# A new opening stage for an attention and mixture-of-experts kernel, and six more filler matmuls near its end

## The chip, the cores and the metric

The kernel runs on the 8 cores of one Trainium2 chip, one batch element on each core, with no traffic between cores. The time is the device time of the slowest core in microseconds (us). Each core has TensorE (matmul, PE in the profile), VectorE (DVE), ScalarE (ACT), GpSimd (POOL) and SyncE (SP, which here only issues transfers). Each engine takes its own instructions in order, and they wait for each other through semaphores.

## The reference

For each batch element: 256 tokens `x` of width 128 attend to 1601 context rows plus themselves, with 16 heads of width 64; then a feed-forward part with 2 shared and 16 routed units of width 128, two experts chosen for each token.

```python
lat = layer_norm(layernorm(x), ln2) * (1 + cond) + cond
kv_in = concatenate(layer_norm(ctx, ln1), lat)          # 1601 + 256 rows
q, k, v = lat @ Wq.T, split(kv_in @ Wkv.T)              # 16 heads of 64
x = x + softmax(q @ k.T / 8) @ v @ Wo.T
n = layernorm(x)
x = x + sum_of_two_chosen_experts(n) + shared_expert(n)  # silu(gate) * up, then down
```

## The kernel before

Keys and values are never formed. The key weights are multiplied into the queries, and the value and output weights into one matrix for each head, so that scores and values both run against the normalised rows themselves. Heads go in 8 pairs (`PAIRS`), rows in 15 tiles of up to 128 (`KT`: 2 of tokens, 13 of context), so the main loop has 120 steps (`NT`). In a step PE computes the scores of tile n+3 (`scores`, 3 matmuls of 512 columns, since each operand is split in a high and a low fp32r part) and adds the values of tile n (`values`, 3 more). ACT takes the exponential twice (`exps`: into `p` and into `p_hi`), POOL forms the low part (`p_lo`), and PE needs it for `values`. There are 3 score banks (`SBANKS`), so `scores(n)` waits for `exps(n - 3)`.

**The opening.** Ahead of the loop, in this order: `x` and the context rows arrive; their mean and variance are taken on DVE, the power -0.5 on POOL; the latent rows (`lat`) are turned; keys and queries of pair 0 are formed and multiplied (`weigh`, result `g_hi` and `g_lo`); rows are normalised (ACT and DVE), turned by PE (`turn_rows`) and copied by ACT into `cols_hi` and `cols_in`; 16 products of `g_hi` and `cols_hi` (`maxima`) are reduced by DVE (`maximum`, L797) to a bound that `shift` subtracts inside the scores. Between them PE forms the value matrices (`value_weights`, 8 parts here, L1066 and L1069). `keep_busy` issues matmuls on a tile of ones (`filler`), whose results nobody reads. The first `scores` matmul of the loop (L1047 on `score`) waits for `shift`.

**The feed-forward weights** (`units`, 18 units) are fetched by SP into space that the opening has left: eight late units over `wo_t`, `wv` and `wq_raw` (`late_raw`), the first five over `rows_in` (`first_raw`), then the next five. ACT and POOL split them inside the loop at fixed steps (`SPLIT_STEPS`): unit 0 at pair 1, step 3, right behind `exps(21)`. `split_high(0)` on ACT first waits until the first five have landed:

```python
if u < READY and u % BATCH == 0:
    act.wait_ge(weights_in, 16 * (u // BATCH + 1))
```

SP issues these transfers in the order of its program, and its waits are part of that order:

```python
sp.wait_ge(value_copied, VALUE_PARTS)
sp.wait_ge(wq_split, 1)
sp.dma_start(late_raw[:, :, :], a["units"][:, READY:UNITS, :]).then_inc(late_in, 16)
sp.wait_ge(cols_split, COL_CHUNKS)
sp.wait_ge(rows_split, len(GROUPS))
```

`wq_split` is raised by POOL when it has formed `wq_lo`, the low part of the query weights; `wq_raw` may be overwritten only then.

Of the kernel before, what the change touches and what calls it, by code (L numbers as in the profile page):

```python
# [53 lines left out]
MAXW = COLS // 4 // 2 * 2  # L54
MAXR = -(-(SC - 3 * MAXW) // 2) * 2
# [20 lines left out]
DVE_ROWS = [range(LATS + 3, LATS + FULL // 2), range(LATS + FULL // 2, KT - 4)]  # L76
# [3 lines left out]
BUSY = (10, 8, 6, 7)  # L80
# [44 lines left out]
FIRST = [("lat",), ("wk", 0, 0), ("wk", 1, 0), ("q", 0), ("g", 0, 0), ("g", 0, 1)]  # L125
# [25 lines left out]
def build(nc, a, out):  # L151
    ctx = ExitStack()
    with ctx:
# [46 lines left out]
        vec_t = sb("vec_t", [P, 5])  # L200
# [34 lines left out]
        last_part = sb("last_part", [P, D])  # L235

# [37 lines left out]
        vec_in = sem("vec_in")  # L274
        first_wk_in = sem("first_wk_in")
        first_wq_in = sem("first_wq_in")
        wk_in = sem("wk_in")
        wq_in = sem("wq_in")
        value_in = sem("value_in")
# [19 lines left out]
        dve_rows = sem("dve_rows")  # L299
        act_rows = sem("act_rows")  # L300
        lat_high = sem("lat_high")
        lat_done = sem("lat_done")
        wq_high = sem("wq_high")
# [70 lines left out]
        def value_bank(j):  # L374

            return (o_ps[:, 1, :], score[:, SBANKS - 1, :])[j % 2 if j < 2 * VALUE_PARTS else 0]
# [4 lines left out]
        def _(sp):  # L381
# [6 lines left out]
            sp.dma_start(wv[:, :, :], a["wv"]).then_inc(value_in, 16)  # L388
            sp.dma_start(wo_t[:, :, :], a["wo_t"]).then_inc(value_in, 16)
# [5 lines left out]
            sp.wait_ge(wq_split, 1)  # L395
# [13 lines left out]
        def _(pool):  # L409
# [7 lines left out]
                                    pattern=[[-1, P]], channel_multiplier=1)  # L417
            nc.gpsimd.memset(wk[0][0][:, :, 0:1].bitcast(F32), 0.0)
            nc.gpsimd.memset(wk[0][1][:, :, 0:1].bitcast(F32), 0.0).then_inc(consts_done, 1)
            link = [0]  # L420
# [13 lines left out]
            pool.wait_ge(vec_in, 16)  # L434
# [6 lines left out]
            nc.gpsimd.tensor_scalar(q_affine[:, 1:2], lat_b[:], Q_SCALE, None, ALU.mult).then_inc(affine_done, 1)  # L441


            for h, (lo, hi) in enumerate(CTX_HALVES):
# [3 lines left out]
                if h == 0:  # L448

                    pool.wait_ge(rows_ready, 1)  # L450
                    nc.gpsimd.tensor_copy(rows_in[:, 0:LATS, 1:D], normed2[:, :, 1:D]).then_inc(token_rows, 1)


            chain(nc.gpsimd.tensor_scalar(t2[:], ident[:], lat_w[:], None, ALU.mult))
            chain(nc.gpsimd.tensor_scalar(t2[0:1, 1:P], minus_one[:].to_broadcast([1, D - 1]), lat_w[0:1, :], None, ALU.mult))
            nc.gpsimd.tensor_copy(t2[:, 0:1], lat_b[:]).then_inc(t2_done, 1)

            for e in range(E):
                nc.gpsimd.memset(expert_no[:, :, e], float(e))
            nc.gpsimd.memset(weight[:], 0.0)  # L460
            nc.gpsimd.memset(inverse_e[:], float(np.exp(-1.0)))
            pool.sem_inc(lows_done, R32)


            pool.wait_ge(others_wq_high, 1)
            nc.gpsimd.tensor_tensor(wq_lo[:, P:], wq_raw[:, P:], wq_hi[:, P:].bitcast(F32), ALU.subtract).then_inc(wq_split, 1)
# [6 lines left out]
            for g, (lo, hi) in enumerate(GROUPS):  # L473
# [7 lines left out]

# [8 lines left out]
            for n in range(NT):  # L490
                if n not in LATE_LOWS:
# [4 lines left out]
                                            ALU.subtract).then_inc(lows_done, 1)  # L496
                at = ((n - LEAD) // KT, (n - LEAD) % KT)
# [23 lines left out]
        def _(act):  # L521
            act.dma_start(vec_t[:, :], a["vec_t"]).then_inc(vec_in, 16)

            act.dma_start(wk_t[:, 0:P], a["wk_t"][:, 0:P]).then_inc(first_wk_in, 16)
            act.dma_start(wq_raw[:, 0:P], a["wq_t"][:, 0:P]).then_inc(first_wq_in, 16)
# [12 lines left out]
            def value_weights_out(j):  # L538

                act.wait_ge(value_multiplied, j + 1)  # L540
# [16 lines left out]
            def queries_high(p):  # L557
                take(("q", p), lambda m: [(q_hi[rows, SX * h:SX * h + SX], m[HEAD[h], 0:SX]) for h in range(2) for rows in HEAD], q_hi_done)

            def weighed_high(p):  # L560
                for s in range(2):
                    take(("g", p, s), lambda m: [(g_hi[p % 2][:, s, :], m)], g_hi_done)

# [25 lines left out]
            def beside(u):  # L589
# [4 lines left out]
                elif u[0] == "g" and u[2] == 1:  # L594
                    weighed_high(u[1])

# [8 lines left out]
            def fold(t, w, bias, signal):  # L605

                chain(nc.scalar.activation(t[:], ident[:], ACT.Copy, scale=w))
                chain(nc.scalar.activation(t[0:1, 1:P], minus_one[:].to_broadcast([1, D - 1]), ACT.Copy, scale=w[0:1, :]))
                nc.scalar.activation(t[:, 0:1], bias, ACT.Copy).then_inc(signal, 1)

# [8 lines left out]
            act.wait_ge(vec_in, 16)  # L619
            act.wait_ge(consts_done, 1)  # L620
            fold(t1, vec_t[:, 1:2], vec_t[:, 2:3], t1_done)
            act.wait_ge(first_wq_in, 16)
            nc.scalar.activation(wq_hi[:, 0:P], wq_raw[:, 0:P], ACT.Copy).then_inc(wq_high, 1)
# [785 lines left out]
```

## Time and profile before

| | us |
|---|---|
| median of 3 runs | 299.64 (299.29 to 299.82) |
| the profiled execution, whole | 300.99 |
| its span on the slowest core (core 3), first to last instruction | 299.2 |
| spans of the eight cores | 295.7 to 299.2 |
| opening on core 3, until the first `scores` matmul | 34.4 |
| PE busy | 283.1 (95%) |

A row of the timeline gives the start, the duration, engine, line, operation, output and inputs, how many instructions it merges, and in brackets how long the engine was idle before it and what ended that. A matmul in full float32 shows as two records. All times below are of one profiled execution; unless a core is named they are of core 3.

### The profile page before, as it was taken

How to read it: one execution, taken by the hardware profiler on the slowest of the kernel's cores; microseconds unless marked ns; L12 is line 12 of the kernel's file. 1: busy time of each engine (PE TensorE's matmuls, PEld its weight loads, DVE VectorE, ACT ScalarE, POOL GpSimd, SP SyncE). 2: the span in 40 equal slices, each digit the busy share in tenths (PEclk: the TensorE clock that was granted, in tenths of full speed). 3: DMA queues.
4: the chain of work that ended last, by engine and by line, in shares of the span. 5: the costliest groups of instructions: out<-in, count | busy, mean ns of one | idle time of the engine just before them, and what ended most of it. 6: DMA issues, size and time to landing. Idle time of an engine off the chain costs nothing.

```text
span 299.2 us, 4472 instructions; the slowest of 8 cores (295.7 to 299.2 us)
## 1 busy us (share of the span) xinstructions
PE 283.1 (95%) x1467; PEld 231.8 (77%) x1467; DVE 195.9 (65%) x435; ACT 194.2 (65%) x392; POOL 203.6 (68%) x214
## 2 busy tenths in 40 slices
PE   6699899989999998999999999999999999978996
PEld 4476587758888886788888878887888788658995
DVE  3687875784578657875686578668657417347563
ACT  3695696548666855785677568756866797634552
POOL 3388396437787754978777877776888979713553
PEclk9999999999999999999999999999999999999887
DMA  7701710000000000300000000000000000000000
GB/s 167 243 2 43 231 70 2 0 0 0 2 0 0 3 1 0 97 37 0 2 1 0 0 3 0 0 3 0 0 2 0 0 3 0 1 0 0 3 2 18
DMA packets 2405, 7.02 MB, mean 23 GB/s; under 512 B 525, under 2 KB 1230, under 8 KB 2254
## 3 DMA queue, kind: packets, MB, share of 16 engines
q1 hardware_dynamic: 1806, 6.53, 7.4%
q10 hardware_dynamic: 576, 0.20, 0.3%
q8 instruction: 12, 0.20, 0.3%
q14 instruction: 11, 0.09, 0.1%
HBM read 6.60 MB, written 0.13 MB: 22 GB/s over the span
## 4 chain that ended last, share of the span: by engine, by line
PE 82%; DVE 6%; ACT 3%; DMA 3%; issue 3%; POOL 2%; ACTq 0%; DVEq 0%; POOLq 0%
PE score L1047 10%; PE score L1049 10%; PE score L1048 10%; PE o_ps L1047 9%; PE o_ps L1049 9%; PE o_ps L1048 9%; PE misc L1118 7%; DMA early<-in_wq_t 3%; PE misc L1181 2%; PE misc L1180 2%; PE o_ps L1069 2%; DVE part_max L797 1%; PE misc L1078 1%; PE misc L1047 1%; PE misc L1104 1%
## 5 line engine op out<-in xcount | busy, mean ns | idle before, releaser
L495 POOL TENSOR_TENSOR p_lo<-p,p_hi 128x512 fp32r<-128x512 f32 (+1 forms) x116 | 150.6, 1302 | 56.9 <-ACT p_hi L574 47.4
L573 ACT ACTIVATE p<-score 128x512 f32<-128x512 f32 (+1 forms) x120 | 72.3, 602 | 68.3 <-PE score L1049 68.0
L797 DVE TENSOR_REDUCE part_max<-misc 128x1 f32<-128x464 f32 (+1 forms) x128 | 76.4, 636 | 29.6 <-PE misc L1118 27.3
L574 ACT ACTIVATE p_hi<-score 128x512 fp32r<-128x512 f32 (+1 forms) x120 | 71.7, 598 | 0.0
L1047 PE MATMUL o_ps<-p_hi,keys_split 128*128 128x512 f32 (+1 forms) x120 | 49.0, 408 | 0.4 <-POOL p_lo L495 0.3
L1047 PE MATMUL score<-g_hi,keys_split 128*128 128x512 f32 (+1 forms) x120 | 47.8, 398 | 1.1 <-DVE g_hi L808 1.0
L1049 PE MATMUL score<-g_lo,keys_split 128*128 128x512 f32 (+1 forms) x120 | 47.4, 395 | 0.0
L1049 PE MATMUL o_ps<-p_lo,keys_split 128*128 128x512 f32 (+1 forms) x120 | 47.4, 395 | 0.0
L1048 PE MATMUL o_ps<-p_hi,keys_split 128*128 128x512 f32 (+1 forms) x120 | 47.2, 393 | 0.0
L1048 PE MATMUL score<-g_hi,keys_split 128*128 128x512 f32 (+1 forms) x120 | 47.2, 393 | 0.0
L1118 PE MATMUL misc<-keys_split,g_hi 128*128 128x464 f32 x96 | 34.2, 408 | 1.2 <-DVE projections L764 1.0
L1047 PEld LDWEIGHTS score<-g_hi,keys_split 128*128 128x128 f32 (+1 forms) x120 | 22.1, 184 | 7.0 <-issue 1.9
L1049 PEld LDWEIGHTS score<-g_lo,keys_split 128*128 128x128 f32 (+1 forms) x120 | 22.1, 184 | 6.0
L1048 PEld LDWEIGHTS score<-g_hi,keys_split 128*128 128x128 f32 (+1 forms) x120 | 22.2, 185 | 5.8
L1049 PEld LDWEIGHTS o_ps<-p_lo,keys_split 128*128 128x128 f32 (+1 forms) x120 | 22.5, 187 | 5.2
L1047 PEld LDWEIGHTS o_ps<-p_hi,keys_split 128*128 128x128 f32 (+1 forms) x120 | 22.6, 188 | 3.8 <-POOL p_lo L495 1.5
L1048 PEld LDWEIGHTS o_ps<-p_hi,keys_split 128*128 128x128 f32 (+1 forms) x120 | 22.7, 189 | 2.5 <-issue 0.2
L1118 PEld LDWEIGHTS misc<-keys_split,g_hi 128*128 128x128 f32 x96 | 17.7, 188 | 7.7 <-issue 1.7
L517 POOL TENSOR_TENSOR p_lo<-p,p_hi 128x256 fp32r<-128x256 f32 x17 | 12.3, 733 | 9.6 <-ACT p_hi L707 7.8
L764 DVE TENSOR_TENSOR g_lo<-misc,g_hi 128x512 fp32r<-128x512 f32 x16 | 10.3, 687 | 9.8 <-ACT g_hi L535 9.7
L1227 PE MATMUL o_ps<-filler 128*128 128x512 f32 x46 | 13.7, 443 | 1.4 <-DVE filler L855 1.4
L772 DVE CAST q_hi<-misc 64x256 fp32r<-64x256 f32 x28 | 11.8, 422 | 4.2 <-PE misc L1049 3.9
(231 smaller groups left out, 477.0 us busy)
## 6 DMA issues: line engine op xcount, KB each, us to landing
early<-in_units SPq DMA_DIRECT2D x2, 960.0 KB, 5.6
early<-in_units SPq DMA_DIRECT2D x1, 1536.0 KB, 7.5
early<-in_ctx SPq DMA_DIRECT2D x2, 384.0 KB, 5.7
early<-in_wv SPq DMA_DIRECT2D x1, 512.0 KB, 7.3
early<-in_wo_t SPq DMA_DIRECT2D x1, 512.0 KB, 9.3
early<-in_wk_t SPq DMA_DIRECT2D x1, 448.0 KB, 10.0
early<-in_wq_t SPq DMA_DIRECT2D x1, 448.0 KB, 10.5
x_in<-in_x SPq DMA_DIRECT2D x1, 128.0 KB, 2.2
```

The lines of the kernel that those rows point to most:

```text
L495: nc.gpsimd.tensor_tensor(p_lo[0:k, n % RP, :], p32[0:k, n % R32, :], p_hi[0:k, n % RP, :].bitcast(F32), ALU.subtract).then_inc(lows_done, 1)
L517: nc.gpsimd.tensor_tensor(hidden_lo[:, u % RH, :], hidden[:, u % RH, :], hidden_hi[:, u % RH, :].bitcast(F32), ALU.subtract).then_inc(low_ ...
L573: nc.scalar.activation(p32[0:k, n % R32, :], score[0:k, n % SBANKS, :], ACT.Exp)
L574: nc.scalar.activation(p_hi[0:k, n % RP, :], score[0:k, n % SBANKS, :], ACT.Exp).then_inc(exps_done, 1)
L764: ins = nc.vector.tensor_tensor(dst, src, hi.bitcast(F32), ALU.subtract)
L772: ins = nc.vector.tensor_copy(q_hi[rows, SX * h:SX * h + SX], misc[HEAD[h], i, 0:SX])
L797: nc.vector.tensor_reduce(part_max[:, j // 4, j % 4:j % 4 + 1], misc[:, i, 0:width], AX.X, ALU.max).then_inc(emptied[i], 1)
L1047: mm(dst, lo, x_hi, start=start, stop=False)
L1048: mm(dst, hi, x_hi, start=False, stop=False)
L1049: return mm(dst, hi, x_lo, start=False, stop=stop)
L1118: return mm(m[:, 0:MAXW], lhs(0), cols_hi[:, SX + MAXW * c:SX + MAXW * (c + 1)], start=True, stop=True)
L1227: mm(o_ps[:, bank, :], filler[:, 0:P], filler[:], start=True, stop=True)
```

## The change

- **Transfers.** Condition and norms, the first 128 columns of the key weights and of the query weights come in one transfer (`head`, 128x261) in place of three. `wv` and `wo_t` come in two halves each.
- **Pair 0.** Its keys, query and weighing run in plain float32 on one part, with no high and low split: `queries(0)` is one matmul for three, `first_weigh` four float32 matmuls of 64 rows for eight fp32r ones of 128.
- **Value products.** They are issued in turn on rows 0 to 63 and 64 to 127, into two banks, the first eight ahead of `turn_rows(0)`, the others after maxima 4 and 5. The last four value parts of this stage come in halves between maxima, the very last behind `shift(0)`.
- **Who does what.** The `t1` matrix moves to DVE, `t2k` to POOL, `t2` to ACT; five context rows are normalised by POOL. The 16 maxima go through the columns in another order, with 512 or 418 columns each; maxima 1 to 4 have a filler matmul ahead of them. The low parts of the rows, groups 1 to 3, and their high parts 2 and 3 move behind steps 0 to 7 of the main loop. ACT copies the query high part of pair 2 for DVE.
- **Query weights.** `wq_hi` and `wq_lo` are formed in two pieces: pairs 1 and 2 in the opening (ACT, POOL), pairs 3 to 7 in the loop (DVE at pair 1, step 1; POOL behind `p_lo` of step 21). SP waits for the second piece.
- **Near the end.** `WARM` gives 15 fillers in place of 9 ahead of the turning of the last outputs.

```diff
-WARM = (9, 4, 2)
+WARM = (15, 4, 2)
+POOL_ROWS = [range(LATS + 4, LATS + FULL // 2), range(LATS + FULL // 2, KT - 4)]
-BUSY = (10, 8, 6, 7)
+BUSY = (9, 2, 4, 2)
+OTHERS_WQ_LOW = KT + 6
+VALUE_PRODUCTS_AFTER = {4: range(0, 2), 5: range(2, 4)}
+PADDED = range(1, 5)
+EARLY_WQ = 3
+ROWS_LOW = {1: 2, 2: 5, 3: 7}
+ROWS_HIGH = {2: 1, 3: 2}
...
             sp.wait_ge(value_copied, VALUE_PARTS)
-            sp.wait_ge(wq_split, 1)
+            sp.wait_ge(wq_split, 2)
             sp.dma_start(late_raw[:, :, :], a["units"][:, READY:UNITS, :]).then_inc(late_in, 16)
...
-            act.dma_start(vec_t[:, :], a["vec_t"]).then_inc(vec_in, 16)
-
-            act.dma_start(wk_t[:, 0:P], a["wk_t"][:, 0:P]).then_inc(first_wk_in, 16)
-            act.dma_start(wq_raw[:, 0:P], a["wq_t"][:, 0:P]).then_inc(first_wq_in, 16)
+            act.dma_start(head[:, :], a["head"]).then_inc(head_in, 16)
...
+                if n == OTHERS_WQ_LOW:
+                    pool.wait_ge(others_wq_high, 2)
+                    nc.gpsimd.tensor_tensor(wq_lo[:, EARLY_WQ * P:], wq_raw[:, EARLY_WQ * P:], wq_hi[:, EARLY_WQ * P:].bitcast(F32),
+                                            ALU.subtract).then_inc(wq_split, 1)
...
+                    if p == 1 and k == 1:
+                        dve.wait_ge(wq_in, 16)
+                        nc.vector.tensor_copy(wq_hi[:, EARLY_WQ * P:], wq_raw[:, EARLY_WQ * P:]).then_inc(others_wq_high, 1)
...
+                for n in quarters:
+                    for o in range(2):
+                        ins = mm(value_bank(2 * g + o)[:, n * P:n * P + P], wv[HEAD[o], 4 * g + n, :], wo_t[HEAD[o], 4 * g + n, :], start=True, stop=True)
```

POOL in the middle of pair 1. The long row of `p_lo` ends with step 21; `first_split` is the low part of unit 0. Before:

```order
L495 TENSOR_TENSOR p_lo<-p,p_hi 128x512 [waits values_done,exps_done] x12
L495 TENSOR_TENSOR p_lo<-p,p_hi 65x512 [waits values_done,exps_done]
L495 TENSOR_TENSOR p_lo<-p,p_hi 128x512 [waits values_done,exps_done] x9
L501 TENSOR_TENSOR first_split<-early,first_split 128x384 [waits first_high]
L495 TENSOR_TENSOR p_lo<-p,p_hi 128x512 [waits values_done,exps_done]
```

And of the change, from the same place (steps 8 to 22):

```order
L519 TENSOR_TENSOR p_lo<-p,p_hi 128x512 [waits values_done,exps_done] x4
L519 TENSOR_TENSOR p_lo<-p,p_hi 65x512 [waits values_done,exps_done]
L519 TENSOR_TENSOR p_lo<-p,p_hi 128x512 [waits values_done,exps_done] x9
L526 TENSOR_TENSOR projections<-early,projections 128x640 [waits others_wq_high]
L532 TENSOR_TENSOR first_split<-early,first_split 128x384 [waits first_high]
L519 TENSOR_TENSOR p_lo<-p,p_hi 128x512 [waits values_done,exps_done]
```

The low part of the query weights of pairs 3 to 7 (128x640) stands between step 21 and unit 0; before, `wq_lo` was formed in the opening.

SP behind the opening's transfers, before and of the change (`early` holds `late_raw`, 128x3072, and `first_raw`, 128x1920):

```order
L392 DMA router_t<-in_router_t 128x16
L396 DMA early<-in_units 128x3072 [waits wq_split,value_copied]
L402 DMA early<-in_units 128x1920 [waits rows_split,cols_split]
L402 DMA early<-in_units 128x1920 [waits units_split]
L404 DMA out<-acc 128x128 [waits added]
```

```order
L408 DMA router_t<-in_router_t 128x16
L412 DMA early<-in_units 128x3072 [waits wq_split,value_copied]
L418 DMA early<-in_units 128x1920 [waits rows_split,cols_split]
L418 DMA early<-in_units 128x1920 [waits units_split]
L420 DMA out<-acc 128x128 [waits added]
```

The order is the same, and the count that the first wait asks of `wq_split` is 2 in place of 1, as the diff shows.

PE in the opening of the change, from the weighing of pair 0 to the first maximum (`o_sb` holds its keys and query):

```order
L1183 MATMUL misc<-o_sb 128x256 [waits emptied0]
L1183 MATMUL misc<-o_sb 128x256
L1115 MATMUL score<-early 128x128 [waits value_in0]
L1115 MATMUL o_ps<-early 128x128
L1115 MATMUL score<-early 128x128
L1115 MATMUL o_ps<-early 128x128
L1115 MATMUL score<-early 128x128
L1115 MATMUL o_ps<-early 128x128
L1115 MATMUL score<-early 128x128
L1115 MATMUL o_ps<-early 128x128
L1145 MATMUL score<-ident,early 128x128 [waits act_rows,dve_rows,token_rows]
```

Before, no value product stood ahead of the first maximum, and each group of four (L1066) stayed on one half of the rows.

## Rows read from the trace of the kernel before

**Rows 1.** The page: busy time by engine, chain that ended last.

```profile
PE 283.1 (95%) x1467; PEld 231.8 (77%) x1467; DVE 195.9 (65%) x435; ACT 194.2 (65%) x392; POOL 203.6 (68%) x214
PE 82%; DVE 6%; ACT 3%; DMA 3%; issue 3%; POOL 2%; ACTq 0%; DVEq 0%; POOLq 0%
```

**Rows 2.** Timeline of PE, opening: start, duration, what, idle before.

```profile
7.37 0.49 PE L1078 MATMUL misc<-t,early 128*128 128x128 f32 x2 [1.46 <-DMA early<-in_wk_t]
...
12.05 0.49 PE L1078 MATMUL misc<-t2k,early 128*128 128x128 f32 x2 [2.34 <-ACT t2k L609]
...
19.86 0.92 PE L1118 MATMUL misc<-keys_split,g_hi 128*128 128x464 f32 x2
20.71 1.16 PE L1066 MATMUL o_ps<-early 64*128 64x128 f32 x8
```

**Rows 3.** Timeline of ACT, opening.

```profile
9.82 0.31 ACT L623 ACTIVATE projections<-early 128x128 fp32r<-128x128 f32 x1 [4.80 <-DMA early<-in_wq_t]
...
13.16 1.26 ACT L614 ACTIVATE early<-early,shrunk,rstd 128x127 f32<-128x127 f32 x3
14.44 1.55 ACT L535 ACTIVATE q_hi<-misc 64x256 fp32r<-64x256 f32 x4
...
18.67 1.09 ACT L535 ACTIVATE g_hi<-misc 128x512 fp32r<-128x512 f32 x2
```

**Rows 4.** Timeline of DVE, opening.

```profile
6.89 1.26 DVE L746 BATCH_NORM_STATS2 stats<-early 128x6 f32<-128x128 f32 x6 [1.49 <-DMA early<-in_ctx]
...
29.04 3.76 DVE L797 TENSOR_REDUCE part_max<-misc 128x1 f32<-128x464 f32 x6 [0.43 <-PE misc L1118]
```

**Rows 5.** Timeline of POOL, opening.

```profile
9.06 1.37 POOL L446 TENSOR_TENSOR rstd<-rstd,minus_half 128x6 f32<-128x6 f32 x1 [2.73 <-DVE rstd L871]
...
15.83 0.63 POOL L454 TENSOR_SCALAR t<-ident,lat_w 128x128 f32<-128x128 f32 x1
...
25.84 1.54 POOL L478 TENSOR_TENSOR keys_split<-early,keys_split 128x640 fp32r<-128x640 f32 x1
```

**Rows 6.** Timeline of PE, from the last maximum to the main loop.

```profile
33.06 0.40 PE L1129 MATMUL misc<-ident_r,neg_max 128*1 128x128 f32 x4 [0.40 <-DVE neg_max L802]
34.43 0.47 PE L1047 MATMUL score<-g_hi,keys_split 128*128 128x512 f32 x1 [0.97 <-DVE g_hi L808]
```

**Rows 7.** Timeline of SP's queue: transfers behind the opening.

```profile
27.64 0.33 SPq L396 DMA_DIRECT2D early<-in_units  x1
34.48 89.20 SPq L402 DMA_DIRECT2D early<-in_units  x2
```

**Rows 8.** Issues on core 3: count, KB each, median us to landing.

```profile
early<-in_units SPq DMA_DIRECT2D x2, 960.0 KB, 5.6
early<-in_units SPq DMA_DIRECT2D x1, 1536.0 KB, 7.5
...
early<-in_wv SPq DMA_DIRECT2D x1, 512.0 KB, 7.3
```

**Rows 9.** Timeline around unit 0's split.

```profile
78.69 0.59 ACT L574 ACTIVATE p_hi<-score 128x512 fp32r<-128x512 f32 x1
...
79.17 0.52 ACT L583 ACTIVATE first_split<-early 128x384 fp32r<-128x384 f32 x1
...
79.36 1.29 POOL L495 TENSOR_TENSOR p_lo<-p,p_hi 128x512 fp32r<-128x512 f32 x1 [0.52 <-ACT p_hi L574]
```

**Rows 10.** Timeline of PE: scores of step 25.

```profile
85.96 0.40 PE L1047 MATMUL score<-g_hi,keys_split 128*128 128x512 f32 x1
```

**Rows 11.** Core 1, PE: idle ahead of the second keys, opening.

```profile
12.24 0.80 PE L1078 MATMUL misc<-t2k,early 128*128 128x128 f32 x2 [3.56 <-ACT t2k L609]
```

**Rows 12.** Core 1 by stretch: last columns granted clock, DMA share, GB/s.

```profile
12.00:14.00 2.00, 1.76 (x7) 1.66 (x8) 1.93 (x16) 1.51 (x6) 0.00 (x0) 0.50 0.57 208
14.00:16.00 2.00, 2.00 (x10) 1.57 (x9) 1.91 (x11) 1.95 (x6) 1.71 (x2) 0.70 0.02 8
```

**Rows 13.** Who PE waited for, 34.4 to 80: us, times, longest.

```profile
PE misc L1129 <- DVE neg_max L802: 1.2, 1, 1.2
```

**Rows 14.** Timeline of PE near the end.

```profile
263.51 2.31 PE L1227 MATMUL o_ps<-filler 128*128 128x512 f32 x9
267.41 0.33 PE L1289 MATMUL misc<-ident,y 128*128 128x128 f32 x1 [1.59 <-DVE y L954]
```

More of the change, by code:

```diff
@@ L235, in build @@
         last_part = sb("last_part", [P, D])
+        first_q = o_sb[0][:, 0, 0:SX]
+        first_keys = [o_sb[1][:, t, 0:D] for t in range(2)]
         y = sb("y", [P, QT, D])
@@ L555, in keys_high, with first_keys_out @@
                 take(("wk", s, c), outs, wk_hi_done)
-            def queries_high(p):
-                take(("q", p), lambda m: [(q_hi[rows, SX * h:SX * h + SX], m[HEAD[h], 0:SX]) for h in range(2) for rows in HEAD], q_hi_done)
+            def first_keys_out(t):
+                first = 1 - t
+                take(("wk", t, 0), lambda m: [(first_keys[t][:, first:D], m[:, first:D])])
             def weighed_high(p):
@@ L562, in weighed_high, with first_weighed_high @@
                     take(("g", p, s), lambda m: [(g_hi[p % 2][:, s, :], m)], g_hi_done)
+            def first_weighed_high():
+                for h in range(2):
+                    take(("g", 0, h), lambda m: [(g_hi[0][:, :, SX * h:SX * h + SX], m.rearrange("p (s n) -> p s n", s=2))], g_hi_done)
             def exps(n):
@@ L595, in beside @@
                     weighed_high(u[1])
+                elif u == ("q", 2):
+                    take(u, lambda m: [(q_hi[rows, SX * h:SX * h + SX], m[HEAD[h], 0:SX]) for h in range(2) for rows in HEAD], q_hi_done)
             link = [0]
@@ L635, in _ @@
+            take(("q", 0), lambda m: [(first_q, m[:, 0:SX])])
+            first_keys_out(1)
             act.wait_ge(rstd_done, 2)
             normalise(0)
-            queries_high(0)
+            first_weighed_high()
+            for j in range(2):
+                cols_high_copy(j)
+            for j in range(2):
+                value_weights_out(j)
+            for j in range(2):
+                cols_copy(j)
             act.wait_ge(rstd_done, 3)
             normalise(1)
-            for j in range(COL_CHUNKS):
-                c = columns(j)
-                act.wait_ge(turned_cols, j + 1)
-                nc.scalar.activation(cols_hi[:, c], turned_bank(j)[:, 0:c.stop - c.start], ACT.Copy).then_inc(cols_high, 1)
-                if j == 1:
-                    weighed_high(0)
@@ L646, in _ @@
[L646 to L657 removed]
+            value_weights_out(2)
@@ new lines, in _ @@
+            for j in range(2, COL_CHUNKS):
+                cols_high_copy(j)
+            value_weights_out(3)
+            for j in range(2, COL_CHUNKS):
+                cols_copy(j)
+            value_weights_out(4)
+            act.wait_ge(wq_in, 16)
+            nc.scalar.activation(wq_hi[:, P:EARLY_WQ * P], wq_raw[:, P:EARLY_WQ * P], ACT.Copy).then_inc(others_wq_high, 1)
+            rows_high(0)
+            value_weights_out(5)
+            fold(t2, lat_w[:], lat_b[:], t2_done)
+            value_weights_out(6)
@@ L668, in _ @@
                         split_high(SPLIT_AT.index((p, k)))
+                    for g in (2, 3):
+                        if (p, k) == (0, ROWS_HIGH[g]):
+                            rows_high(g)
                     if k == 0 and p >= 1:
```

313 lines of the change are left out of this document (178 added, 135 removed).

## The prediction

> **What bounds the kernel now.** I read the page first: PE is busy for 95% of the span and holds 82% of the chain that ended last [rows 1]. So in the main loop the other engines count only where PE has to wait for them. PE waits in the opening, which lasts until the first `scores` matmul at 34.43 [rows 6], so the timelines of the opening come next, engine by engine. The reader is to see a chain of small steps there. PE gets the first key weights at 7.37 and the second keys only at 12.05 [rows 2]; ACT sits idle for 4.80 until 9.82, when the query weights land, and everything queued behind it is late [rows 3]. The first maximum starts at 19.86 [rows 2]; the sixteen reductions end at 29.04 + 3.76 = 32.80 [rows 4]. Last, because the diff touches a wait of SP, I read the queue of transfers and the place where its product is used: the late units go out at 27.64 and the first five at 34.48 [rows 7], and ACT splits unit 0 at 79.17, some 39 us after those had landed [rows 7 to 9].
>
> **The opening: minus 7.2.** The chain through the query weights goes. One transfer brings them, and keys, query and latent rows are done before the context rows' statistics. What is left is the chain of the context rows: landed at 6.89, power -0.5 on POOL from 9.06 to 10.43 [rows 4, 5], 0.2 for the product behind it, so normalising starts at about 10.7. ACT has three rows, 1.26 [rows 3]; POOL two, priced by its 128x128 operation of 0.63 [rows 5]: both end at 12.0. PE reaches the same place by another way: the first halves of the value weights are as many bytes as `wv`, which took 7.3 from its issue near 2.65 [rows 8], so they are there at 10; `first_weigh` ends near 10.7; then come the eight value products. Four of them took 1.08, start of the first to start of what follows (of the 1.16 that the row has, with the end of the last) [rows 2]; eight take 2.16, until 12.9, then four turnings of about 0.13 until 13.4, and one 0.5 copy on ACT. First maximum at 14.0, not 19.86: 5.9 earlier. The two copies of `g_hi` (1.09 for two of this size [rows 3]) are done at 13.1.
>
> The stage of the maxima took 13.2, from 19.86 to the shift at 33.06 [rows 2, 6]. DVE alone needs 16 times 0.627 (3.76 for six [rows 4]), or 10.0; the other widths have the same sum. In the new order I count about 1.9 of holes: the second eight products (2.16) are put in after maxima 4 and 5 and wait for two ACT copies at about 16.6, and maximum 8 waits for ACT, which normalises four rows first. 10.0 + 0.5 for the first product + 1.9 = 12.4, so 0.8 less. The shift to the first scores keeps its 1.37 [rows 6]. Six fillers less cost nothing, since fillers cover waits. That gives 6.7. ACT's value parts end before the shift does. Behind the first step, the shift of pair 1 waits 1.2 for DVE [rows 13]; ACT now copies the query of pair 2 beside DVE's reductions, which I price at 0.5 to 0.6 of that. Together 7.2. Bounds: 5.5 (rows land 1 us later on the slowest core, and another hole) and 9.0 (no holes, and the products cheaper).
>
> **What moves into the loop: plus 0.2.** POOL gets 1.54 for a group of rows [rows 5] behind step 2, less behind 5 and 7. It was up to a step ahead, so I price it at nothing; without that cover it is 1.5 once. ACT gets one value copy and two row copies ahead of the keys of pair 1; those end up to 0.8 later, and PE had no slack against them. I take 0.2 as what is not absorbed; the bounds are 0 and 1.5.
>
> **The units: plus 10.6.** This term decides. `wq_split` reaches 2 only when POOL has formed the second part of `wq_lo`, behind `p_lo` of step 21. In the time frame of before: `p_lo(21)` runs from 79.36 to 80.65 [rows 9]; the second part has 640 columns, and such an operation took 1.54 [rows 5], so SP is released at 82.2. Ahead of that wait SP's queue has nothing left; behind it stand the late units and, in program order, the first five. ACT, having done `exps(21)`, stands at `split_high(0)` from 79.2 and waits for these first five. Queued behind it are `exps(22)` and all that follow; `scores(25)` on PE needs the bank of step 22, which before started at 85.96 [rows 10].
> How long do the transfers take? The late units alone took 7.5, five units alone 5.6 [rows 8]. One behind the other the second pays only for its bytes: between 960 KB (5.6) and 1536 KB (7.5) lie 576 KB and 1.9 us, so 960 KB more are 3.2. So 7.5 + 3.2 = 10.7, landing at 92.9. Then 0.5 for unit 0 [rows 9] and 1.1 for the two exponentials of step 22: `scores(25)` at 94.5, a stall of 8.6. Nothing takes it up, since PE is the bound on both sides.
> PE also loses its clock. On core 1 an idle time of 3.56 ended at 12.24 [rows 11], and the granted clock was 0.50 from 12 to 14 and 0.70 from 14 to 16 [rows 12]: 2 us at 1.2 GHz and a good part of the next two, about 1.6 us of work lost. After 8.6 us of idle time I take 2.0. The Trainium skill, TensorE: Matmul & The Clock Gate, section Part 1: The HAM clock gate, has an idle engine fall to half rate until activity releases it; by that rule the loss is as the row has it, and the trace agrees (0.50).
> Together 10.6. Bounds: 8.7 (transfers in 9.3, 1.5 for the clock) and 12.0 (transfers in 11.7, 2.4).
>
> **The fillers near the end: 0.** Nine take 2.31 from 263.51 and then PE is idle for 1.59 before 267.41 [rows 14]. Six more at 0.22 need 1.3, so the idle time covers them; uncovered they would cost up to 0.1 on a core where the norm is ready sooner. The clock behind that gap was full already, so there is nothing to win either.
>
> **Sum.** -7.2 + 0.2 + 10.6 + 0 = +3.6. The profiled execution took 300.99, its twin after the change 304.6. The median of the runs is 1.35 lower than the profiled one, so I carry the difference over: 299.64 + 3.6 = **303.2**.
>
> **Rivals.**
> 1. *The products on alternating halves of the rows run side by side.* Before, all four of a group stayed on one half and took 1.08 [rows 2], so no row shows the mix. If two halves overlap fully, each eight take 1.08, not 2.16, and `first_weigh` is cheaper too; the first maximum is then bound by the context rows (13.5), and the hole behind maxima 4 and 5 shrinks by 0.6: 1.1 less in all, 302.1. The Trainium skill, TensorEngine Tiling (Array Packing), section Tiling Modes, states that different tiles can execute their loads and matmuls in parallel; by it this rival is the right one. No run so far shows it. Chance 0.33; still slower than before.
> 2. *The first five units don't wait behind the late ones* (the other side: faster). If they land as if alone, 5.6 after the release at 82.2, `scores(25)` starts at 89.4: a stall of 3.5, with some 1.6 for the clock. Then -7.2 + 0.2 + 5.1 = -1.9, 297.7. It decides from a landing time under 7.7 on: then stall and clock together stay under 7.0. For it: only the issue order, 0.4 apart, puts one behind the other. Against it: in the opening, `wv` with 512 KB issued behind others landed in 7.3, where 960 KB alone take 5.6 [rows 8], so a transfer does pay for what is queued ahead. If both share evenly, it is 8.5 or so, and the total 300.5. The Trainium skill, DMA: Bandwidth & Descriptors, section Queues, rings and completion order, has each engine consume its descriptors in ring order; by that the late units go first, and the forecast's 10.7 stands. Chance 0.12, of which 0.07 for more or less even sharing, which lands near before.
> 3. *The wait of SP doesn't reach PE*, because ACT's step has more room than I see. Only the opening counts: -7.0, 292.6. Against it: ACT has nothing but `exps` behind it, and three score banks are all the lead there is. Chance 0.04.
> 4. *The opening gives less*: the clock drops there too, as on core 1 [rows 12], or PE waits for the value weights. Then -5 and 305.5 or more. Chance 0.08.
>
> **How the numbers follow.** Forecast as such 0.43 (own range 302.4 to 305), rivals 0.33, 0.12, 0.04 and 0.08. A measurement of this kernel can tell about 0.2% (0.6 us) from no change. Slower by over that: 0.43 + 0.33 + 0.08 = 0.84; faster: 0.04 of rival 3 and 0.05 of rival 2, 0.09; within it: the 0.07 of rival 2 in which the two transfers share the engines more or less evenly. The range takes in the forecast, rival 1 and most of rival 4, and leaves out rivals 2 and 3 and the far end: 300.8 to 305.5.
>
> **What would show it.** First maximum (on `misc`, 512 columns) near 14 and first `scores` near 27.4; value products with start-to-start times of 0.27 (forecast) or half (rival 1). In SP's queue the late units and the first five issued within 1 us of each other near 75 (82.2 less the 7 of the opening), not at 28 and 34. ACT idle some 14 us ahead of the first `first_split`, released by a transfer; PE idle 8 to 9 us ahead of one `scores`, then matmuls at 0.43 start to start in place of 0.23 for some 3 us. The loop from pair 2 on unchanged; the fillers near the end with an idle time of about 0.3 behind them. I am wrong if the first five land under 7.7 after their issue, or if `exps(22)` doesn't stand behind them.

## The result: 321.4 us, slower by 7.4%

The change takes 321.44 us (median of 4 runs, 319.85 to 321.73), the kernel before on the same chip 299.47 (299.25 to 299.82). The ratio is 1.0744, interval 1.0723 to 1.0765. I had said 303.2. The direction is right; the size is not, and the missing 18 us are not in a place where I had looked.

The spans by core of the profiled execution (and the mean granted clock) show where to look:

```profile
core 4: 316.0 us, clock 0.894
core 5: 319.4 us, clock 0.890
core 6: 300.9 us, clock 0.983
core 7: 298.8 us, clock 0.988
```

Cores 0 to 5 stand at 316.0 to 319.4, cores 6 and 7 at 300.9 and 298.8, on the same program. The time is that of the slowest core, so this is the first thing to explain.

**What came as forecast.** PE on core 5, in the opening: the value products, the turnings, the first maximum, and the first scores of the loop.

```profile
12.21 0.27 PE L1115 MATMUL score<-early 64*128 64x128 f32 x1
12.25 0.27 PE L1115 MATMUL o_ps<-early 64*128 64x128 f32 x1
12.32 0.27 PE L1115 MATMUL score<-early 64*128 64x128 f32 x1
...
13.23 1.09 PE L1145 MATMUL score<-ident,early 128*128 128x128 f32 x8
14.57 0.38 PE L1199 MATMUL misc<-keys_split,g_hi 128*128 128x256 f32 x1 [0.25 <-ACT keys_split L657]
...
26.11 0.40 PE L1210 MATMUL misc<-ident_r,neg_max 128*1 128x128 f32 x4 [1.20 <-DVE neg_max L863]
...
27.48 0.47 PE L1102 MATMUL score<-g_hi,keys_split 128*128 128x512 f32 x1
```

The first maximum starts at 14.57 (19.86 in [rows 2]) and the first scores at 27.48 (34.43 in [rows 6]); over the eight cores the first scores start at 26.4 to 27.5. Then SP's queue, the late units and the first five:

```profile
75.20 0.33 SPq L412 DMA_DIRECT2D early<-in_units  x1
75.62 0.38 SPq L418 DMA_DIRECT2D early<-in_units  x1
```

They were at 27.64 and 34.48 [rows 7]. ACT, the split of unit 0 (idle time ahead of it in brackets, and what ended it):

```profile
86.13 0.52 ACT L616 ACTIVATE first_split<-early 128x384 fp32r<-128x384 f32 x1 [13.90 <-DMA early<-in_units]
```

It was at 79.17 with no idle time [rows 9]. And PE, last matmul ahead of the gap and first ones behind it:

```profile
78.62 0.40 PE L1104 MATMUL o_ps<-p_lo,keys_split 128*128 128x512 f32 x1
87.68 0.79 PE L1102 MATMUL score<-g_hi,keys_split 128*128 128x512 f32 x1 [8.66 <-ACT p_hi L607]
88.27 0.63 PE L1103 MATMUL score<-g_hi,keys_split 128*128 128x512 f32 x1
88.70 0.63 PE L1104 MATMUL score<-g_lo,keys_split 128*128 128x512 f32 x1
```

The first five land 10.5 us after their issue, ACT waits 13.90, PE 8.66, and the matmuls behind the gap are 0.43 apart. Over the eight cores PE is idle for 6.7 to 8.8.

**What did not.** Core 5 by stretch. The columns: busy time of PE, its weight loads, DVE, ACT and POOL with counts, then the granted clock, the share of the transfer engines, GB/s.

```profile
88.00:92.00 4.00, 4.00 (x11) 3.20 (x11) 1.09 (x2) 3.37 (x8) 4.00 (x4) 0.50 0.00 0
92.00:96.00 4.00, 4.00 (x21) 3.15 (x20) 2.67 (x7) 2.17 (x4) 4.00 (x5) 0.92 0.00 0
93.00:94.00 1.00, 1.00 (x7) 0.64 (x5) 0.89 (x3) 0.52 (x2) 1.00 (x2) 1.00 0.00 0
96.00:100.00 4.00, 4.00 (x20) 3.38 (x19) 3.78 (x8) 2.57 (x5) 3.21 (x3) 0.81 0.00 0
100.00:240.00 140.00, 139.27 (x632) 119.32 (x631) 87.19 (x167) 86.77 (x164) 91.52 (x75) 0.81 0.02 8
...
255.00:260.00 5.00, 5.00 (x26) 3.98 (x25) 3.33 (x5) 3.71 (x8) 3.93 (x4) 1.00 0.00 0
```

And core 6 of the same execution:

```profile
96.00:100.00 4.00, 4.00 (x21) 3.25 (x19) 3.86 (x8) 3.09 (x6) 3.25 (x3) 1.00 0.00 0
100.00:240.00 140.00, 138.79 (x713) 116.11 (x712) 97.12 (x188) 96.31 (x184) 105.80 (x86) 1.00 0.02 8
```

Both come back to full speed (2.4 GHz, 1.00; core 5 from 93 to 94). Core 6 stays there; core 5 drops after 94 to 0.81 of it and stays until about 255. In the same 140 us it runs 632 matmuls where core 6 runs 713, a share of 0.886. Over the 160 us at 0.81 that is 160 x 0.114 = 18.2 us, and the two spans are 18.5 apart. Nothing waits for anything in that stretch: PE is busy for 139 of 140 us in both. In the page's row of the granted clock it is the long run of eights:

```profile
PEclk9999999999678888888888888888888899999999
```

The cores drop in pairs (0 and 1, 2 and 3, 4 and 5, 6 and 7). In five executions of the change it was 3, 4, 4, 1 and 2 of the four pairs: 14 of 20, never none. One is enough to set the time.

The stretch has nearly the same length wherever a kept trace has it in the loop. In the change and in e8, e11 and e13 below, 18 cores drop, and each of them stays at 0.81 for 159 to 162 us, though e11 is another kernel and starts at 101 us. By their mean clocks, a few pairs in executions without a kept trace stayed longer (0.878 to 0.884 in e11, where the kept one has 0.892). Core 7 of e13, where the stretch starts at 91:

```profile
88.00:90.00 2.00, 2.00 (x12) 1.53 (x11) 1.32 (x4) 1.30 (x3) 2.00 (x3) 1.00 0.00 0
92.00:251.00 159.00, 158.27 (x713) 135.51 (x712) 98.14 (x190) 97.44 (x184) 106.49 (x87) 0.81 0.02 7
253.00:260.00 7.00, 7.00 (x32) 5.66 (x31) 2.57 (x4) 6.11 (x12) 4.79 (x5) 1.00 0.00 1
```

### The profile page after: what moved, and what is told of

It is laid out like the page before. It is cut to its first block and busy times, and to the rows that moved or that the text cites. A ratio compares the mean times of both kernels' runs of the same rounds, so it can differ in the third digit from the quotient of the medians.

```text
span 319.4 us, 4464 instructions; the slowest of 8 cores (298.8 to 319.4 us)
## 1 busy us (share of the span) xinstructions
PE 300.2 (94%) x1468; PEld 250.6 (78%) x1468; DVE 191.4 (60%) x419; ACT 192.4 (60%) x388; POOL 207.7 (65%) x222
## 5 line engine op out<-in xcount | busy, mean ns | idle before, releaser
L858 DVE TENSOR_REDUCE part_max<-misc 128x1 f32<-128x418 f32 (+1 forms) x128 | 76.7, 638 | 48.2 <-PE misc L1201 34.8
L1102 PE MATMUL score<-g_hi,keys_split 128*128 128x512 f32 (+1 forms) x120 | 51.2, 426 | 8.8 <-ACT p_hi L607 8.7
L1102 PE MATMUL o_ps<-p_hi,keys_split 128*128 128x512 f32 (+1 forms) x120 | 52.0, 434 | 0.4 <-POOL p_lo L519 0.3
L1103 PE MATMUL score<-g_hi,keys_split 128*128 128x512 f32 (+1 forms) x120 | 50.6, 422 | 0.0
L1104 PE MATMUL score<-g_lo,keys_split 128*128 128x512 f32 (+1 forms) x120 | 50.5, 421 | 0.0
L1104 PE MATMUL o_ps<-p_lo,keys_split 128*128 128x512 f32 (+1 forms) x120 | 50.5, 421 | 0.0
L1103 PE MATMUL o_ps<-p_hi,keys_split 128*128 128x512 f32 (+1 forms) x120 | 50.5, 421 | 0.0
L1102 PEld LDWEIGHTS score<-g_hi,keys_split 128*128 128x128 f32 (+1 forms) x120 | 24.6, 205 | 15.9 <-ACT p_hi L607 9.1
L1201 PE MATMUL misc<-keys_split,g_hi 128*128 128x418 f32 (+1 forms) x96 | 35.0, 430 | 0.9 <-DVE projections L818 0.7
L1104 PEld LDWEIGHTS score<-g_lo,keys_split 128*128 128x128 f32 (+1 forms) x120 | 24.6, 205 | 6.0
L1103 PEld LDWEIGHTS score<-g_hi,keys_split 128*128 128x128 f32 (+1 forms) x120 | 24.6, 205 | 5.7
L1102 PEld LDWEIGHTS o_ps<-p_hi,keys_split 128*128 128x128 f32 (+1 forms) x120 | 25.1, 209 | 3.7 <-POOL p_lo L519 1.5
L1103 PEld LDWEIGHTS o_ps<-p_hi,keys_split 128*128 128x128 f32 (+1 forms) x120 | 25.1, 209 | 2.7 <-issue 0.2
L532 POOL TENSOR_TENSOR first_split<-early,first_split 128x384 fp32r<-128x384 f32 x10 | 10.0, 1004 | 11.6 <-ACT first_split L616 11.6
L548 POOL TENSOR_TENSOR p_lo<-p,p_hi 128x256 fp32r<-128x256 f32 x17 | 12.4, 736 | 8.0 <-ACT p_hi L756 6.3
```

The costliest lines, as they stand in the source:

```text
L532: nc.gpsimd.tensor_tensor(w_lo(u), w_raw(u), w_hi(u).bitcast(F32), ALU.subtract).then_inc(units_split, 1)
L548: nc.gpsimd.tensor_tensor(hidden_lo[:, u % RH, :], hidden[:, u % RH, :], hidden_hi[:, u % RH, :].bitcast(F32), ALU.subtract).then_inc(low_ ...
L858: nc.vector.tensor_reduce(part_max[:, part, c:c + 1], misc[:, i, 0:width], AX.X, ALU.max).then_inc(emptied[i], 1)
L1102: mm(dst, lo, x_hi, start=start, stop=False)
L1103: mm(dst, hi, x_hi, start=False, stop=False)
L1104: return mm(dst, hi, x_lo, start=False, stop=stop)
```

## The experiments

All with the kernel before on the same chip; e1 to e4 ran as one series and e5, e8, e9 and e10 as a second, both on one chip; e6 and e11 to e13 ran as a third, on another chip. "At 0.81" is a pair of cores whose mean clock over an execution is under 0.91; a stretch at 0.81 that begins near the end, as in the kernel before, doesn't make one. Idle times are from the one profiled execution of each kernel. Ratios given for an experiment are over its executions without such a pair (for e6, also without the one of 296.14 us).

| kernel | PE idle near 80, by core | pairs at 0.81 | us without | us with |
|---|---|---|---|---|
| kernel before (three series) | none | 0 of 144 | 298.7 to 301.4 | none |
| change (first result, e8) | 6.5 to 8.8 | 35 of 52 | none | 319.9 to 322.0 |
| e1, e5, e6: first five units ahead | none | 0 of 64 | 291.5 to 296.1 | none |
| e9: the same, issued later | 0.95 to 3.3 | 0 of 24 | 295.5 to 296.5 | none |
| e4, e13: change, `wq_lo` earlier | 3.4 to 5.6 | 1 of 16, 15 of 32 | 299.7 to 300.3 | 316.6 to 318.0 |
| e2, e11: old opening, units late | 4.8 to 7.2 | 3 of 16, 17 of 32 | 308.0 to 308.3 | 325.1 to 339.7 |
| e3, e12: change, gap filled, ones | 0 to 0.2 | 3 of 16, 8 of 48 | 301.4 to 302.3 | 319.0 to 334.2 |
| e10: change, gap filled, real rows | 0 to 0.2 | 0 of 32 | 301.1 to 302.9 | none |

**e1, the first five units ahead of SP's wait.** My theory: the gap at 79 sets off the long stretch at 0.81. The rival: the new opening or the new loop work does.

```diff
-            sp.wait_ge(value_copied, VALUE_PARTS)
-            sp.wait_ge(wq_split, 2)
-            sp.dma_start(late_raw[:, :, :], a["units"][:, READY:UNITS, :]).then_inc(late_in, 16)
             sp.wait_ge(cols_split, COL_CHUNKS)
             sp.wait_ge(rows_split, len(GROUPS))
             for u in range(0, READY, BATCH):
                 if u:
+                    sp.wait_ge(value_copied, VALUE_PARTS)
+                    sp.wait_ge(wq_split, 2)
+                    sp.dma_start(late_raw[:, :, :], a["units"][:, READY:UNITS, :]).then_inc(late_in, 16)
                     sp.wait_ge(units_split, u)
```

> The change, with one edit: SP issues the first five units ahead of the wait for the second part of the low query weights, and the late units behind them. My theory: the clock of 13/16 (0.81) from 100 to 246 us in the change is set off when all cores start dense matmuls again together after an idle time of 7 to 9 us, and that idle time is SP's wait alone. Then with this edit PE has no idle time near 79, the granted clock stays at 1.00 until the last stage, and the time is 299.5 - 7 = 292 to 293. Rival: the new opening, or the work moved into the loop, draws the clock down by itself. Then PE has no idle time but the clock still goes to 0.81, and the time is some 310 (321.4 less the 10 to 11 of idle time and restart).

Measured: 292.48 us (292.12 to 294.09) against 300.05, ratio 0.9763 (0.9732 to 0.9794). SP's queue in it:

```profile
43.43 0.33 SPq L418 DMA_DIRECT2D early<-in_units  x1
75.58 0.33 SPq L416 DMA_DIRECT2D early<-in_units  x1
```

PE has no idle time near 79. Its core 5 by stretch, the same columns as above:

```profile
79.00:88.00 9.00, 9.00 (x45) 7.21 (x44) 7.42 (x17) 5.96 (x12) 7.86 (x7) 1.00 0.01 5
100.00:240.00 140.00, 138.79 (x704) 115.73 (x704) 92.33 (x179) 97.47 (x186) 106.46 (x86) 1.00 0.03 8
```

So with everything of the change but the order of these transfers, no core drops, and the kernel beats both others. The opening alone does not set it off.

**e2, the old opening with late units.** The kernel before, with SP held back so that PE runs dry.

```diff
-            sp.wait_ge(wq_split, 1)
+            sp.wait_ge(lows_done, 22 + R32)
```

> The kernel before, with one edit: SP's first wait behind the opening is for the low part of step 21 of the main loop, not for the low query weights. The opening stays the old one. My theory: ACT waits some 12 us for the first five units, PE is idle for about 7 (1.5 less than in the change, which forms the query weights' low part ahead of the signal), restarts at 1.2 GHz and then most cores sit at 0.81 until about 250: 299.5 + 7 + 2 + 17 to 19 = 325 to 328. Rival, that the new opening is needed for the 0.81: clock back at 1.00 a few us after the gap, time 308 to 309.

Measured: 307.99, 326.91, 308.27 and 326.64 us, with PE idle for 4.9 to 7.1. Three pairs of 16 at 0.81, where the kernel before without the gap has none of 144. The gap does it in the old kernel too, though less often than in the change; that left open whether the length of the gap counts or something of the new code (e11).

**e3, the gap filled.** The change with 40 matmuls on the tile of ones ahead of `scores(25)`, results unread, so that PE is idle for 0.2 us at most.

```diff
+                    if (p, k) == (1, 7):
+                        i, turn = TURNS.turn(("max", 2, 12))
+                        pe.wait_ge(emptied[i], turn)
+                        for _ in range(40):
+                            mm(misc[:, i, :], filler[:, 0:P], filler[:], start=True, stop=True)
```

> The change, with 40 matmuls on a tile of ones put on PE ahead of scores(25), where PE is idle for 7 to 9 us in the change (40 at 0.216 are 8.6). SP's wait stays, so ACT waits 14 us as before. If it is PE's idle time and the restart from it that sets off the 0.81, the granted clock stays at 1.00 and the time is 299.5 - 7 + 9 = 301 to 302. If the 0.81 needs only that the dense work with real data stops and starts again together on all cores (ones draw little), the restart at 1.2 GHz is gone but the 0.81 stays: some 319 to 320.

Measured: 301.35, 334.18, 302.22 and 319.17 us. The loss at 1.2 GHz behind the gap is gone, but three pairs of 16 still dropped, one of them (in the execution of 334.18) with a mean of 0.817 over its whole span. A stretch of 160 us makes a mean of about 0.90, so that pair was at 0.81 long before the filled gap. Of the other two (0.891 and 0.905) it can be the cause: an idle PE is thus not needed. What was left of my theory, as a guess: PE draws less while it is idle or busy on ones than on real rows, and the rise behind it is what counts. No trace shows what PE draws.

**e4, the second part of `wq_lo` two steps earlier** (`OTHERS_WQ_LOW = KT + 4` for `KT + 6`).

> The change, with the second part of the low query weights formed behind step 19 in place of step 21. SP is released some 3.5 us earlier, so PE's idle time is about 5 in place of 8.7. If any idle time that lets the clock fall to 1.2 GHz sets off the 0.81, the time is 321.4 - 3.7 = 317 to 318. If a shorter gap doesn't set it off, it is 299.5 - 7 + 5 + 1.5 = 299.

Measured: 299.92, 317.99, 299.67 and 300.31 us; PE idle for 3.5 to 5.5, one pair of 16 at 0.81.

**e8, the change again, unedited**, for the count beside e9 and e10.

> The change once more, unedited, on the same chip as the experiments with a shorter gap. In its first five executions 14 of 20 pairs of cores (0 and 1, 2 and 3, and so on) had the clock at 0.81 for some 150 us. If the length of the gap sets how often a pair loses the clock (idle 4 to 5.5 us: 1 of 16 pairs; 5 to 7: 3 of 16; 7 to 9: 14 of 20), it is more than half of the pairs here too, in nearly every execution at least one, so the time is 319 to 322 again. If it was that chip alone, the rate is as in the second experiment, some 3 of 16, and about half of the executions take 301 to 302.

Measured: 321.28 us (320.63 to 321.56, 8 runs), 21 pairs of 32, at least one each time.

**e9, a short gap.** The kernel of e1, with a wait for the low parts of step 21 ahead of the first five units.

```diff
+            sp.wait_ge(lows_done, 22 + R32)
```

> The first experiment, with the first five units' issue held until the low part of step 21 is done, the late units still behind them. By the prediction's own sum (signal at 80.65 in the time frame of before, 4.8 to 5.6 for 960 KB alone, 1.6 for unit 0 and the two exponentials, against 85.96) PE is idle for 1.2 to 2 us. Theory, a long gap is needed: clock stays at 1.00, no pair at 0.81, time 292.5 + 1.5 to 2 = 294 to 295. Rival, a short stop of all cores at once is enough for 0.81 in some executions: some at 310 or more.

Measured: 296.09 us (295.48 to 296.53), ratio 0.9877 (0.9847 to 0.9907), no pair of 24 at 0.81. As e4, with its longer gap, had only 1 of 16 on this chip, that doesn't show that a short gap never sets it off. PE on its core 7, which has the longest gap:

```profile
81.25 0.80 PE L1103 MATMUL score<-g_hi,keys_split 128*128 128x512 f32 x1 [3.27 <-ACT p_hi L608]
```

It costs 3.6 us against e1: up to 3.3 of idle time, and on half of the cores some 3 us at a granted clock of 0.50 behind it.

**e10, the gap filled with real rows.** As e3, but the 40 matmuls multiply parts of `cols_hi` by each other.

```diff
+                            mm(misc[:, i, :], cols_hi[:, SX:SX + P], cols_hi[:, SX:SX + 512], start=True, stop=True)
```

> As the third experiment (40 matmuls on PE in the gap), but on real data (a tile of the high columns against 512 of them) in place of ones. PE then stays as busy and draws about as much as in the main loop. In the third experiment 3 of 16 pairs still lost the clock though PE was never idle. If it is the change in what TensorE draws, seen by a pair of cores, that sets off the 0.81, no pair loses it here: 301 to 302 in every execution. If it has to do with the gap of the other engines, or with chance alone, some pairs lose it as with ones.

Measured: 301.93 us (301.11 to 302.85, 8 runs), ratio 1.0075 (1.0051 to 1.0099), no pair of 32 at 0.81, in the series in which the change had 21 of 32. The transfers of 2.5 MB, ACT's wait and POOL's are all as in the change; only PE differs. The filled stretch:

```profile
80.45 9.26 PE L1368 MATMUL misc<-keys_split 128*128 128x512 f32 x40
```

That excludes the transfers and the other engines as the cause by themselves. None of 32 pairs on real rows beside 3 of 16 on ones in e3, on the same chip, suggests that the operands count too. By executions it is none of 8 beside 2 of 4, which is little to go by.

**e5, e1 with 9 fillers near the end in place of 15.**

> The kernel of the first experiment (first five units ahead of the wait) with 9 fillers near the end in place of 15. My prediction gave the six fillers nothing, since PE is idle for 1.6 us there anyway: same time within 0.5 us of 292.5, granted clock of the last stage unchanged. Rival: the idle time that six more fillers close is what lets the last stage run at full clock (in the kernel before most cores show 0.81 behind 276 us, with the first experiment nearly none). Then the last stage falls to 0.81 again on some cores and the slowest core loses 1 to 2.5 us: 294 to 295.

Measured: 292.74 us (292.29 to 294.77) against 299.22, ratio 0.9787 (0.975 to 0.9824). The six fillers are worth nothing that these runs can tell, as I had put it. In e5 PE waits 1.59 behind its nine, in e1 0.24 behind its fifteen:

```profile
256.67 3.67 PE L1308 MATMUL o_ps<-filler 128*128 128x512 f32 x15
260.57 0.33 PE L1378 MATMUL misc<-ident,y 128*128 128x128 f32 x1 [0.24 <-DVE y L1009]
```

**e6, the value products not on alternating halves.** The kernel of e1 with the two loops of the products exchanged: four on one half of the rows, then four on the other.

```diff
-                for n in quarters:
-                    for o in range(2):
+                for o in range(2):
+                    for n in quarters:
```

> The kernel of e1 with one thing changed: each eight value products run four on the upper half of the rows and then four on the lower half, not on alternating halves. If alternating halves overlap and the products lie on the path to the first scores, each eight cost about 1.08 us more (0.13 to 0.27 from start to start in place of 0.035 to 0.07), and the time is 293 to 294 against 292.5. If DVE's chain of reductions sets the end of the opening anyway, there is no difference: 292.3 to 292.8. The clock is at 1.00 on all cores in either case.

Measured: 292.82 us (291.53 to 296.14), ratio 0.9726 (0.9702 to 0.975). The first eight products on core 7:

```profile
12.88 0.72 PE L1115 MATMUL score<-early 64*128 64x128 f32 x5
...
13.77 0.72 PE L1115 MATMUL o_ps<-early 64*128 64x128 f32 x5
14.42 1.09 PE L1145 MATMUL score<-ident,early 128*128 128x128 f32 x8
```

From the first to the turnings 1.54 us, against 13.23 - 12.21 = 1.02 in the change. The overlap gives 0.5 for each eight. On cores where the products start late this lies on the path: on core 5 of the change the turnings start at 13.23 with no idle time ahead. Where they start early the rows set the pace, as on core 3 of the change:

```profile
12.79 1.06 PE L1145 MATMUL score<-ident,early 128*128 128x128 f32 x8 [0.89 <-ACT early L643]
```

Half a microsecond on some cores is less than these runs can tell, so the time doesn't show it.

**e11, the old opening again, units released by the scores of step 22** (`scores_done, 23` in place of `lows_done, 22 + R32` in e2).

> The kernel before, with SP's transfer of the late units released by the scores of step 22 in place of wq_lo, so that the first five units land some 2 us later than in e2. PE idle 6.5 to 9 us on the cores, as in the change, but with the old opening, no second wq_lo and nine fillers. Theory A (the length of the gap that all cores share decides how often a pair of cores ends up at 0.81): about two thirds of the pairs of cores at a mean clock of about 0.89, nearly every execution near 328 us. Theory B (something of the new opening or of the change's loop work is needed as well): few pairs, as in e2 (3 of 16), and most executions near 310.

Measured: 327.68 us (325.14 to 339.72, 8 runs), 17 pairs of 32 at 0.81, one in every execution. The gap didn't grow as I had meant: 4.8 to 7.2, since the scores of step 22 end about when the low part of step 21 does. Its core 6 and, in the second fence, its core 4:

```profile
110.00:250.00 140.00, 139.30 (x633) 119.33 (x632) 85.91 (x168) 85.02 (x160) 91.98 (x75) 0.81 0.03 8
260.00:300.00 40.00, 37.73 (x192) 30.34 (x191) 18.37 (x45) 25.93 (x52) 26.13 (x22) 1.00 0.00 1
```

```profile
110.00:250.00 140.00, 138.80 (x707) 115.53 (x706) 93.81 (x181) 96.87 (x185) 105.32 (x86) 1.00 0.02 8
```

The same picture as in the change, with nothing of the new opening. Theory B falls. In the execution of 339.72 two pairs have a mean of 0.81 and 0.83, too low for 160 us: they too were at 0.81 ahead of the gap.

**e12, e3 again.**

> The kernel of e3 again (the change with 40 matmuls on a tile of ones in the gap), on the chip that ran e10 (the same 40 on real rows, no pair of 32 at 0.81), to see whether the two differ. If what matters is how much TensorE draws before and after: some pairs at 0.81 (3 of 16 before, so about 5 of 24). If the first result was chance and a busy PE is enough: none.

Measured: 310.65 us (301.35 to 332.87, 12 runs), 8 pairs of 48 at 0.81. Two of the eight (means 0.848 and 0.818, in the execution of 332.87) must have dropped ahead of the filled gap; six are left, in five of 12 executions. With e3 it is 11 of 64 on ones, 8 of them possibly from the filled gap, against 0 of 32 on real rows. But e12 ran on another chip than e10, against what its expectation says, and on that chip e13 has far more such pairs than the same kernel had as e4. So ones don't keep the pairs from dropping; that real rows would have done so on this chip is not shown.

**e13, e4 again.**

> The kernel of e4 again (the second part of wq_lo two steps earlier, gap 3.5 to 5.5 us), for the count: 1 of 16 pairs at 0.81 before. If the share of pairs rises smoothly with the gap: 1 to 5 of 24; if there is a limit between 5 and 7 us: none or one. Executions without such a pair at 299.7 to 300.3.

Measured: 317.39 us (299.99 to 317.56, 8 runs), 15 pairs of 32, far more than I had expected from 1 of 16. Between a gap of 3.4 to 5.6 and one of 4.8 to 7.2 (17 of 32 in the same series) there is no difference that these runs can tell; and the same kernel had few such pairs in one series and many in the next, on the other chip. Whether the chip makes the difference was not tried.

## Why the prediction was wrong, by its own steps

**The failed step** is "PE also loses its clock", in the term of the units, where I wrote "After 8.6 us of idle time I take 2.0". The 2.0 is right for the part that I saw: from 88.27 the matmuls are 0.43 apart, until about 92, and matmuls at 0.43 in place of 0.23 lose a little under half of the 4.4 us. But I stopped at the point where core 1's row of before had come back to speed [rows 12]. Behind it one to four pairs of cores run at 0.81 for 160 us, which costs the slowest core 18 more. The term was not 2.0 but about 20, and the sum not +3.6 but +22.

Could a row of before have warned? The third level was in it: its core 3 in the last stage, columns as above.

```profile
275.00:299.00 24.00, 21.06 (x150) 19.97 (x148) 13.01 (x33) 10.49 (x30) 11.53 (x16) 0.82 0.03 7
```

I had read the granted clock only at 0.50 and 1.00, and took every dip for one that activity ends; that the clock behind the fillers "was full already" holds on this core only until 276. The Trainium skill, TensorE: Matmul & The Clock Gate, section Part 1: The HAM clock gate, has a peak-current limiter that takes a whole die to 13/16 of the clock once a third core of it runs dense matmuls, for as long as the load lasts, and that operands of all ones don't trip. The trace agrees on the level (13/16 is 0.8125). It differs on the rest: in before, in e1 and in e10 all eight cores run dense matmuls at 1.00 for most of the span, the cores drop by pairs, and they come back to 1.00 near 254 under the same load. A reader who had that rule in mind would have put a chance on this case; I had none.

**The opening: right in sum.** From 34.43 to a forecast 27.4; measured 27.48 on core 5. The mean over the cores is 26.8 after and 33.8 before, 7.0 earlier, where 5.9 and 0.8 were priced ahead of that point. e1, with no gap, is 7.6 under before, e5 6.5, e6 7.6, in part by what happens near the end (below). The inner terms missed and balanced out: on core 5 the first maximum comes at 14.57 for 14.0, and the stage of the maxima takes 26.11 - 14.57 = 11.5 for 12.4. The eight products overlap (rival 1 is true of them): 1.02 us where I had 2.16. Only 0.5 of that is the overlap, since e6 without it takes 1.54; I had priced them too high even on one half.

**The loop work: not seen.** e1 has it all. From its first scores to the end it takes 262.7 (mean span 289.4, mean start 26.7); core 0 of before, whose mean clock is 0.999, takes 295.7 - 32.9 = 262.8. The 0.2 that I had put is within what these runs can't tell.

**The stall: right.** PE idle 8.66 for a forecast 8.6, ACT 13.90 for some 14, SP's two issues 0.42 apart near 75, landing 10.5 behind the issue for 10.7. Rivals 2 and 3 are excluded by these rows.

**The fillers near the end: right**, 0 (e5 against e1). But something does happen there that I had not in the sum: core 3 of before ends at 0.82, while core 6 of the change ends at 1.00. Core 3 takes 299.2 - 34.4 = 264.8 from the first scores to the end, core 0, at 0.999, takes 262.8: the end at 0.82 costs 2.0. The sum from core 3 would be 299.2 - 7.0 + 8.7 + 2.0 = 302.9; less those 2.0 it is 300.9, where core 6 stands. Fifteen fillers are not the reason, since with nine (e5) the mean clock is 0.997 or more on 43 of 48 cores; which part of the change is, was not tried. The old opening with a gap (e2, e11) ends at 1.00 on all cores of its kept traces as well, so the new opening isn't needed for that.

**Without the 0.81 the forecast would have held, in part by luck.** Core 6's 300.9 and the 1.8 us that the profiled execution has beside its span (321.23 - 319.4) give an estimate of 302.7; the slowest core without the 0.81 in any execution of the change, at 301.7, gives 303.5. The 303.2 lies between them. But it came from 304.6 for an execution like the profiled one, less 1.35 for the median, and the sum had nothing for the 2.0 that the end gained. No execution of the change was free of the 0.81, in 13.

**What is shown and what is not.** Shown: the 18 us are the stretch at 0.81 (rows of cores 5 and 6); it comes with the gap and goes with it (e1 against the change); the old opening with a gap has it as well (e2, e11, against none of 144 in the kernel before); the transfers and waits of the other engines alone don't bring it (e10); once on, it lasts 159 to 162 us in every kept trace in which it begins in the loop. Suggested by e3 and e12 against e10, not shown: PE idle or on ones, followed by dense matmuls on real rows, sets it off. Open: what in the chip times those 160 us; why it hits one pair and not another; whether all cores must pause at once; how the length of the gap counts; why the share of the same kernel differs between the series and chips (e4 and e13, e2 and e11); and why five pairs (e3, e11, e12) were at 0.81 before the gap.

## What to carry to other kernels

A gap in PE on all cores costs its length, then a stretch at 1.2 GHz, and may cost a third part that is larger than both: read the granted clock of every core for the whole rest of the program, not only until the first matmuls are at full speed again. When a wait is added to a queue that issues transfers, look at what stands behind it that doesn't need it, and issue that first: e1 keeps all of the new opening and is 2.4% faster than before, for three lines moved. A gap filled with matmuls on ones keeps the clock off 1.2 GHz, but e3 and e12 lost pairs to 0.81 all the same. And a row at a level that one can't explain, such as the 0.82 at the end of before, deserves a rival and a chance of its own.

## What the runs showed of the hardware that I had not expected

- TensorE has a third granted level, 0.81, that comes and goes by pairs of cores and lasted 159 to 162 us on the 18 cores of the kept traces in which it begins in the loop. At it, matmuls of 512 columns are 0.262 apart, 1.12 times the 0.234 at 1.00; the clock alone would give 1.23. At one column for each clock, which the 0.43 at 1.2 GHz bears out (512 / 1.2 = 427 ns), 512 columns at 0.8125 of 2.4 GHz are 0.263. So at 0.81 the clock sets the pace, and at 1.00 (0.213) something else does. Two rows of core 5 at 1.00 and two at 0.81:

```profile
28.02 0.39 PE L1104 MATMUL score<-g_lo,keys_split 128*128 128x512 f32 x1
28.25 0.39 PE L1102 MATMUL score<-g_hi,keys_split 128*128 128x512 f32 x1
...
150.48 0.43 PE L1102 MATMUL o_ps<-p_hi,keys_split 128*128 128x512 f32 x1
150.74 0.43 PE L1103 MATMUL o_ps<-p_hi,keys_split 128*128 128x512 f32 x1
```

- Float32 matmuls of 64 rows on alternating halves into two banks start 0.03 to 0.08 apart, where those on one half are about 0.11 apart (0.72 for five, the last one's 0.27 included). The Trainium skill, TensorEngine Tiling (Array Packing), section Key Properties, has different tiles execute in parallel; the trace agrees.
